# Two narrow cross attentions: the softmax shift as one fp32r pass of two rows, and the weights of two key tiles added on VectorE before one sum

## The edit

The negated maximum is split into a part rounded to fp32r and the rest; the two stand in two columns of `neg_max`, which the existing matmul with the identity turns into rows 0 and 1 of each group of 32 rows of `shift`. Both `shift` and the ones it is multiplied with are now fp32r tiles. VectorE adds the exponentials of the two tiles of a visit into a new tile `e_of_both`, and the sum over keys is one set of matmuls over that tile; a visit with one tile sums as before. VectorE does the addition at the start of its visit, ahead of the reduce of the maxima.

```diff
--- before.py
+++ after.py
@@ -904,6 +904,7 @@
         wH = sb("w_hi", [P, 2, 2 * HD], F32R)
         wL = sb("w_lo", [P, 2, 2 * HD], F32R)
         ones = sb("ones_mat", [P, P])
+        onesR = sb("ones_rounded", [P, P], F32R)
         zeros = sb("zeros", [P, HALF], BF16)
         raw = sb("raw", [P, 2, 2, 2 * P])
         cX = sb("cX", [P, 2, 2, 2 * P], F32R)
@@ -915,8 +916,11 @@
         zc = sb("q_of_pair", [P, 2, KD, 2, SEQ])
         mx = sb("max_parts", [P, 8, VISITS])
         nm = sb("neg_max", [P, 8, 32])
-        sh = sb("shift", [P, KD, P])
+        nH = sb("neg_max_hi", [P, 8], F32R)
+        nmx = sb("neg_max_all", [P, 8])
+        sh = sb("shift", [P, KD, P], F32R)
         e = sb("e", [P, 2, 2, TOK])
+        es = sb("e_of_both", [P, 2, TOK])
         kept = m.xnT[:, 0, 0:2 * KD * P].rearrange("p (x c h q) -> p x c h q", x=2, c=KD, h=2)
         den, num = sb("den", [P, KD, SEQ]), sb("num", [P, KD, SEQ])
         Q = ps("scores", [P, PAIRS, 2, KD, P])
@@ -933,10 +937,11 @@
         kb_ready = sem("kb_ready")
         qb_ready, zc_ready = sem("qb_ready"), sem("zc_ready")
         m_full, m_free = sem("m_full"), sem("m_free")
-        max_ready, sh_ready = sem("max_ready"), sem("sh_ready")
+        max_all_done, max_hi, max_ready, sh_ready = sem("max_all_done"), sem("max_hi"), sem("max_ready"), sem("sh_ready")
         q_full = sem("q_full")
         exp_done = sem("exp_done")
         pooled = sem("pooled")
+        added = sem("added")
         acc_read, kept_both = sem("acc_read"), sem("kept_both")
         num_ready, den_ready = sem("num_ready"), sem("den_ready")
         inverted, divided = sem("inverted"), sem("divided")
@@ -1007,6 +1012,7 @@
             def _(pool):
                 pool.sem_inc(c_lo, 2)
                 nc.gpsimd.memset(ones[:, :], 1.0).then_inc(set_up, 1)
+                nc.gpsimd.memset(onesR[:, :].bitcast(F32), 1.0).then_inc(set_up, 1)
                 nc.gpsimd.memset(zeros[:, :], 0.0).then_inc(set_up, 1)
                 nc.gpsimd.memset(nm[:, :, :], 0.0).then_inc(set_up, 1)
 
@@ -1024,7 +1030,7 @@
                                             qT[:, 0:KD, bass.ds(b * SEQ, SEQ)].unsqueeze(2).to_broadcast(wide),
                                             ALU.mult).then_inc(zc_ready, 1)
 
-                pool.wait_ge(set_up, 4)
+                pool.wait_ge(set_up, 5)
                 masked_q(0, 0)
                 masked_q(1, 1)
                 paired_q(0, 0)
@@ -1047,7 +1053,7 @@
             @block.tensor
             def _(pe):
                 pe.wait_ge(w_ready, 1)
-                pe.wait_ge(set_up, 4)
+                pe.wait_ge(set_up, 5)
 
                 def use_maxima(i, *key):
                     at_least(pe, m_free, uses(i, *key))
@@ -1113,7 +1119,7 @@
                                                  zc[rows, c % 2, ch, :, :].rearrange("p h q -> p (h q)"), start=True, stop=False)
                             for r in range(PAIRS):
                                 rows = slice(r * 32, (r + 1) * 32)
-                                last = nc.tensor.matmul(Q[0:n, r, o, ch, :], ones[rows, 0:n], sh[rows, ch, :],
+                                last = nc.tensor.matmul(Q[0:n, r, o, ch, :], onesR[rows, 0:n], sh[rows, ch, :],
                                                         start=False, stop=True)
                     last.then_inc(q_full, 1)
 
@@ -1135,10 +1141,16 @@
                                 f, pair_at = slice(r * 32, (r + 1) * 32), (ch * PAIRS + r) * P
                                 nc.tensor.matmul(acc[f, 0, ch, :], vf[keys, s, o, ch * P + r * 32:ch * P + (r + 1) * 32],
                                                  e[keys, k % 2, o, pair_at:pair_at + P], start=False, stop=False)
-                            for r in range(PAIRS):
-                                f, pair_at = slice(r * 32, (r + 1) * 32), (ch * PAIRS + r) * P
-                                last = nc.tensor.matmul(acc[f, 1, ch, :], ones[keys, 0:32], e[keys, k % 2, o, pair_at:pair_at + P],
-                                                        start=False, stop=(v0 == VISITS - 1 and ch == KD - 1))
+                    two = n_tiles(v0) == 2
+                    if two:
+                        pe.wait_ge(added, i * (2 * (VISITS - 1)) + (k // VISITS * (VISITS - 1) + v0 + 1))
+                    keys = slice(0, P if two else LAST_TILE)
+                    for ch in range(KD):
+                        for r in range(PAIRS):
+                            f, pair_at = slice(r * 32, (r + 1) * 32), (ch * PAIRS + r) * P
+                            src = es[:, k % 2, pair_at:pair_at + P] if two else e[keys, k % 2, 0, pair_at:pair_at + P]
+                            last = nc.tensor.matmul(acc[f, 1, ch, :], ones[keys, 0:32], src, start=False,
+                                                    stop=(v0 == VISITS - 1 and ch == KD - 1))
                     last.then_inc(pooled, 1)
 
                 def shift_rows(i, c, v):
@@ -1170,7 +1182,7 @@
 
             @block.scalar
             def _(act):
-                act.wait_ge(set_up, 4)
+                act.wait_ge(set_up, 5)
                 nc.scalar.copy(flat(wH[:, :, :]), flat(w[:, :, :])).then_inc(w_hi, 1)
 
                 def split_context(i, c, v, ahead):
@@ -1228,7 +1240,7 @@
                 dve.wait_ge(w_hi, 1)
                 nc.vector.tensor_tensor(flat(wL[:, :, :]), flat(w[:, :, :]), flat(wH[:, :, :]).bitcast(F32),
                                         ALU.subtract).then_inc(w_ready, 1)
-                dve.wait_ge(set_up, 4)
+                dve.wait_ge(set_up, 5)
 
                 def split_context(i, c, v, ahead):
                     if not exists(c, v, ahead):
@@ -1248,9 +1260,25 @@
                                             M[:, :, :].rearrange("p x (y n) -> p (x y) n", y=2)[:, :, 0:width],
                                             AX.X, ALU.max).then_inc(m_free, 1)
 
+                def add_tiles(i, c, v):
+
+                    if n_tiles(v) < 2:
+                        return
+                    s = slot(c, v, 0, 2)
+                    dve.wait_ge(exp_done, tiles_done(i, c, v))
+                    if c * VISITS + v >= 2:
+                        dve.wait_ge(pooled, visit(i, c, v, -1))
+                    nc.vector.tensor_tensor(es[:, s, :], e[:, s, 0, :], e[:, s, 1, :], ALU.add).then_inc(added, 1)
+
                 def max_all(i, c, v):
                     dve.wait_ge(m_free, uses(i, c, v, "m1") + 1)
-                    nc.vector.tensor_reduce(nm[:, :, 0], mx[:, :, :], AX.X, ALU.max, negate=True).then_inc(max_ready, 1)
+                    b = i * 2 + (c + 1)
+                    nc.vector.tensor_reduce(nmx[:, :], mx[:, :, :], AX.X, ALU.max, negate=True).then_inc(max_all_done, 1)
+                    dve.wait_ge(max_all_done, b + 1)
+                    nc.vector.tensor_copy(nH[:, :], nmx[:, :]).then_inc(max_hi, 1)
+                    dve.wait_ge(max_hi, b + 1)
+                    nc.vector.tensor_copy(nm[:, :, 0], nH[:, :].bitcast(F32))
+                    nc.vector.tensor_tensor(nm[:, :, 1], nmx[:, :], nH[:, :].bitcast(F32), ALU.subtract).then_inc(max_ready, 1)
 
                 def shift_out(i, c, v):
                     dve.wait_ge(m_full, uses(i, c, v, "shift") + 1)
@@ -1295,6 +1323,8 @@
                         take_pooled(i, c - 1)
                     if v == 6 and -1 <= c < BATCH - 1:
                         shift_out(i, c, v)
+                    if c >= 0:
+                        add_tiles(i, c, v)
                     max_part(i, c, v, 8, 0)
                     split_context(i, c, v, 11)
                     max_part(i, c, v, 8, 1)
```

## The program it belongs to

```python
def _L2_xattn_ref(x, y, Wq, bq, Wk, bk, Wv, bv, Wo, bo):
    q = _split_heads(x @ Wq + bq)
    k = _split_heads(y @ Wk + bk)
    v = _split_heads(y @ Wv + bv)
    scores = jnp.einsum('bqhd,bkhd->bhqk', q, k) * scale
    weights = jax.nn.softmax(scores, axis=-1)
    out = jnp.einsum('bhqk,bkhd->bqhd', weights, v)
    ...
    return out @ Wo + bo
```

## The kernel as it stood

| | |
|---|---|
| median of 3 runs | 6066.94 us (6058.93 to 6075.73) |
| the profiled execution | 6063.47 us, span 6061.8 us |
| mean granted TensorE clock | 0.92 |
| TensorE matmul busy | 5137.5 us, 85% of the span |
| TensorE weight load busy | 4092.1 us, 68% |
| VectorE busy | 3331.0 us, 55% |
| ScalarE busy | 2513.3 us, 41% |
| GpSimd busy | 1086.7 us, 18% |
| shift matmuls, L1116 | 6656 records, 344.8 us busy, mean 277 ns |
| sums of weights, L1140 | 6656 records of 128 keys, 336.6 us busy, mean 275 ns |
| first and last shift matmul | 3143.1 and 5272.9 us (two layers, with others between) |

### Its profile

One profiled execution on the slowest core, in us unless ns is written; L12 is line 12 of the kernel. 1 busy time (PEld: TensorE's weight loads), 2 busy tenths in 40 slices (PEclk: granted clock), 3 DMA queues, 4 the chain that ended last, 5 costly groups with the idle time before them and its releaser, 6 DMA issues. The chain is left out here.

```text
span 6061.8 us, 130783 instructions
## 1 busy us (share of the span) xinstructions
PE 5137.5 (85%) x50736; PEld 4092.1 (68%) x50736; DVE 3331.0 (55%) x5892; ACT 2513.3 (41%) x4608; POOL 1086.7 (18%) x709
## 2 busy tenths in 40 slices
PE   7999999999644799998789999977898999807999
PEld 4767777776422677776467887856687878706888
DVE  4777777776456444443344444435644444395666
ACT  3545554554212344443335555533355555403333
POOL 2343333333323000000200000012100000002222
PEclk9999999999866899999889999988899999958999
DMA  1111111111000000000011111100111111001111
GB/s 61 42 42 40 42 42 40 41 44 34 11 13 15 35 19 24 25 25 23 18 38 33 34 33 31 35 10 27 44 34 32 33 32 33 15 2 35 47 47 46
DMA packets 116691, 193.45 MB, mean 32 GB/s; under 512 B 13586, under 2 KB 95129, under 8 KB 113178
## 3 DMA queue, kind: packets, MB, share of 16 engines
q1 hardware_dynamic: 112442, 176.22, 9.7%
q0 software_dynamic: 3808, 10.45, 1.0%
HBM read 196.04 MB, written 1.05 MB: 33 GB/s over the span
## 5 line engine op out<-in xcount | busy, mean ns | idle before, releaser
L1247 DVE TENSOR_REDUCE b_max_parts<-b_maxima 128x4 f32<-128x1024 f32 (+1 forms) x448 | 498.2, 1112 | 748.3 <-PE b_maxima L1095 743.6
L540 POOL TENSOR_TENSOR b_e_sum<-b_e_sum,b_e 128x1024 f32<-128x1024 f32 (+1 forms) x176 | 422.3, 2400 | 762.7 <-ACT b_e L742 762.7
L1216 ACT ACTIVATE b_e<-b_scores 128x1024 f32<-128x1024 f32 (+1 forms) x416 | 404.8, 1021 | 322.0 <-PE b_scores L1116 322.0
L841 DVE TENSOR_TENSOR b_eL<-b_e,b_eH 128x1024 fp32r<-128x1024 f32 (+1 forms) x208 | 465.7, 2239 | 124.1 <-ACT b_eH L745 123.1
L742 ACT ACTIVATE b_e<-b_pair 128x1024 f32<-128x1024 f32 (+1 forms) x208 | 213.1, 1025 | 451.0 <-PE b_pair L605 451.0
L1112 PE MATMUL b_scores<-b_q_of_pair,b_keys 32*128 32x128 f32 x6656 | 366.9, 289 | 38.6 <-issue 35.1
L605 PE MATMUL b_pair<-b_qH,b_kHX 128*128 128x512 f32 (+1 forms) x832 | 351.3, 422 | 19.8 <-issue 15.7
L794 DVE TENSOR_REDUCE b_max_parts<-b_pair 128x1 f32<-128x1024 f32 (+1 forms) x256 | 252.3, 988 | 188.0 <-PE b_pair L579 188.0
L1116 PE MATMUL b_scores<-b_shift,b_ones_mat 32*128 32x128 f32 x6656 | 344.8, 277 | 0.0
L1136 PE MATMUL b_acc<-b_e,b_values 128*32 128x128 f32 x6656 | 341.5, 278 | 0.0
L1068 PE MATMUL b_kv<-b_cX,b_w_hi 128*128 128x256 f32 (+1 forms) x896 | 261.7, 303 | 88.8 <-ACT b_values L1202 66.7
(11 more groups left out here) (473 smaller groups left out, 14104.8 us busy)
## 6 DMA issues: line engine op xcount, KB each, us to landing
b_raw<-in_ctx_tiles_dram SPq DMA_DIRECT2D x192, 256.0 KB, 2.8
b_raw<-in_ctx_tiles_dram SPq DMA_DIRECT2D x208, 224.0 KB, 2.5
b_w<-in_l_experts_dram SPq DMA_DIRECT2D x64, 384.0 KB, 3.0
b_ctx_tok<-in_ctok_dram SPq DMA_DIRECT2D x17, 1254.5 KB, 5.4
b_ctx_bf<-in_ctxT_dram POOLq DMA_DIRECT2D x17, 400.2 KB, 4.8
b_w<-in_i_experts_dram SPq DMA_DIRECT2D x17, 384.0 KB, 3.0
b_raw<-in_ctx_tiles_dram SPq DMA_DIRECT2D x32, 128.0 KB, 2.7
b_ctx_bf<-in_ctxT_dram POOLq DMA_DIRECT2D x17, 200.1 KB, 5.5
```

The lines of the kernel that those rows point to most:

```text
L540: nc.gpsimd.tensor_tensor(es[0:KT[n], u, :], es[0:KT[n], u, :], e[0:KT[n], s, :], ALU.add).then_inc(es_added, 1)
L841: nc.vector.tensor_tensor(eL[r, s, :], e[r, s, :], eH[r, s, :].bitcast(F32), ALU.subtract).then_inc(eL_ready, 1)
L1216: nc.scalar.activation(e[0:n, s, o, :].rearrange("p (c r n) -> p r c n", c=KD, r=PAIRS), Q[0:n, :, o, :, :], ACT.Exp).then_inc(exp_done, 1)
L1247: nc.vector.tensor_reduce(mx[:, half * 4:half * 4 + 4, (v + ahead) % VISITS], M[:, :, :].rearrange("p x (y n) -> p (x y) n", y=2)[:, :, 0: ...
```

## Measured

The kernel now needs 1.5% less time.

| | before | after |
|---|---|---|
| median | 6066.82 us (6058.93 to 6075.73, 4 runs) | 5979.0 us (5974.74 to 5984.44, 4 runs) |
| ratio, 95% interval | | 0.9853 (0.9842 to 0.9865) |
| span of the profiled run | 6061.8 us | 5978.6 us |
| granted TensorE clock, 3200 to 3900 us | 0.98 | 0.94 |

The account below looks back on a forecast made before the run. The prediction took TensorE to set the pace in the two narrow attentions. Visit gains less losses came to 3.1 us per batch, times 16 batches and two layers: 100 us, giving 5968 us, range 5915 to 6035.

Parts of the forecast that it names:

- The shift: TensorE's four shift matmuls on four row groups: 0.22 us becomes 0.11, saving 0.44 us per two-tile visit, 0.22 per one-tile visit.
- The sums: Sums of weights on TensorE: four groups become two in six visits of seven, another 0.44 us.
- The way to slower: Rival: fp32r passes on row groups don't run together, 0.45 us a group, about 6160 us; chance of slower 0.09.
- Hidden in visits 3 to 5: VectorE's addition fits the 1.31 us between exponentials and first reduce; these visits gain 2.6 us per batch.
- GpSimd in visits 1 and 2: VectorE's addition collides with GpSimd, the late reduce holds TensorE: 1.15 us given back in visit 2, 0.5 in visit 1.
- Visit 0: The addition ahead of the reduce TensorE waits for takes that visit's gain and 0.2 us more.

## Afterwards

### Why the forecast was right, and where it was not

The forecast was 5968 us with a range of 5915 to 6035; the kernel took 5979.0, against 6066.8 before. The gain is TensorE's: in a steady two-tile visit its queue is shorter by some 0.9 us, while the new addition on VectorE is hidden. That gain is cut by one visit in seven, visit 0 of a batch, so much that the kernel is no faster than with the fp32r shift alone (5979.4 us). There the forecast was far too mild. (A visit is a step over two tiles of 128 keys, numbered 0 to 6 in a batch; its length is read from the start of its first exponential to that of the next.)

**The shift (forecast: 0.22 us for four matmuls becomes 0.11).** Right in kind. The four fp32r passes on four row groups do run together: a group steps by 0.14 us, and a score group with its shift group by 0.34 in place of 0.44. So each pair saves 0.10 us where 0.11 was forecast, and the block of all scores and shifts of a visit went from 2.00 to 1.50 us, 0.50 where 0.44 was forecast. The way to slower, passes that run one after another at 0.45 us a group, did not happen. With the shift alone the kernel took 5979.4 us, 0.9848 of before (0.9831 to 0.9864).

**The sums (forecast: 0.44 us in six visits of seven).** Pooling with its sums went from 1.88 us to 1.45, so 0.43.

**Hidden in visits 3 to 5 (forecast: 2.6 us gained there and 0.65 in visit 6, 3.25 in all).** Measured by the starts of the exponentials, visits 3 to 6 gained 3.1 us (29.85 to 26.78): visit 3 gained 0.92, visits 5 and 6 together 1.68, where 1.52 was forecast. (ScalarE starts visit 6's exponential without an idle moment, so how those two share the gain is not TensorE's doing.) Visit 4 has the miss: it gained 0.47, not 0.87. It projects the values of one tile only, so its first maxima are full sooner, and VectorE is still adding. VectorE's timeline there, with TensorE's maxima:

```profile
3339.09 0.61 PE L1101 MATMUL b_maxima<-b_keys_bf,b_q_bf 128*128 128x256 bf16 x4
3339.12 1.23 DVE L1271 TENSOR_TENSOR b_e_of_both<-b_e 128x1024 f32<-128x1024 f32 x1 [2.34 <-ACT b_e L1228]
3340.26 1.22 DVE L1259 TENSOR_REDUCE b_max_parts<-b_maxima 128x4 f32<-128x1024 f32 x1
...
3341.54 0.61 PE L1101 MATMUL b_maxima<-b_keys_bf,b_q_bf 128*128 128x256 bf16 x4 [0.31 <-DVE b_max_parts L1259]
```

**GpSimd in visits 1 and 2 (forecast: the addition slows from 1.2 to 2.5 us beside it, and 0.5 and 1.15 us are given back).** Wrong: nothing was given back. All 192 additions took 1216 to 1227 ns. The one that slowed was GpSimd, whose masking went from a median of 2372 ns to 3317, and its shorter operation in visit 1 from 738 to 1660. Visit 2 gained 0.93 us in full. The timeline of visit 2 shows who came first:

```profile
3325.34 1.23 DVE L1271 TENSOR_TENSOR b_e_of_both<-b_e 128x1024 f32<-128x1024 f32 x1 [2.34 <-ACT b_e L1228]
3325.48 3.32 POOL L1022 TENSOR_TENSOR b_q_bf<-b_own_head,feat_T 128x1024 bf16<-128x1024 f32 x1 [5.46 <-ACT b_e L1228]
...
3326.56 1.23 DVE L1259 TENSOR_REDUCE b_max_parts<-b_maxima 128x4 f32<-128x1024 f32 x1
3327.70 1.25 DVE L1250 TENSOR_TENSOR b_cL<-b_raw,b_cX 128x128 fp32r<-128x128 f32 x1
```

Both wait for the same exponential; VectorE starts 0.14 us earlier and runs at its own pace, GpSimd ends about 0.95 us late. VectorE's next operation with two SBUF inputs, a small one of 0.29 us elsewhere, then takes 1.25 us and ends about when GpSimd does (3328.95 and 3328.80). The reduce between them, from PSUM, is not slowed. The Trainium skill, "SBUF — State Buffer", section "Who interferes with whom" and the part on the two sides before it, says that the two engines share one port pair as an exclusive lock: whichever starts first has it for its whole instruction, the other is blocked, and a tensor_tensor with both inputs in SBUF takes part. The trace agrees, with 1.23 us against 3.32. The forecast took a median of 2.50 us from a place where GpSimd is the first, by 1 us in these lines of the kernel before, and carried it to one where it is the second:

```profile
605.41 2.42 POOL L540 TENSOR_TENSOR b_e_sum<-b_e_sum,b_e 128x1024 f32<-128x1024 f32 x1 [4.11 <-ACT b_e L742]
606.37 2.54 DVE L841 TENSOR_TENSOR b_eL<-b_e,b_eH 128x1024 fp32r<-128x1024 f32 x1
```

**Visit 0 (forecast: 0.2 us lost).** Wrong in size, and this is the main loss. The addition stands on VectorE between the old batch's results and the reduce that TensorE waits for. The forecast had that queue: the wait went from 1.34 to 2.48 us, and from the first score of visit 0 to that of visit 1 it took 9.18 us in place of 8.53, 0.65 more. The forecast put 0.2 there, although a chain on VectorE that begins 0.5 us sooner and gets 1.23 us longer gives 0.7. What it did not have at all is the clock. After the wait of 2.48 us, with TensorE idle, the granted clock was 0.50 between 3366 and 3368 us, which is the level of 1.2 GHz, and 0.73 in the 2 us behind it; after the wait of 1.34 us in the same batch before the change it stayed at 1.00, that is 2.4 GHz. Visits 0 and 1 together went from 16.6 to 18.0 us. With the wait filled with matmuls of zeros the clock stayed at 1.00 and the two visits took 16.35 us, so the clock costs 1.6 us in such a batch. The kernel took 5938.9 us, 40 less than with the stall, but only 25.5 of them are the clock's: by the profiled runs another 11 us lie in layer 9, in the stretches around the loop boundaries (66.4 to 55.6 us for five), where no matmul of zeros stands. The Trainium skill, "TensorE: Matmul & The Clock Gate", section "What's actually happening", has the throttled level as the default that activity releases; the filled stall agrees, since work that computes nothing kept the clock at 1.00.

With the addition of visit 0 put behind the reduces, the kernel took 5921.9 us, 57 less than the change as made: that is queue and clock together, and the stretches around the loop boundaries have no part in it (130.8 and 131.0 us). The addition and single sum alone took 6071.6 us, 1.0006 of before (0.9993 to 1.0019): what that half gains elsewhere it gives back in visit 0 and in the slow clock behind it (in the profiled run some 8 us more, made up by shorter stretches around the loop boundaries than the edit accounts for). On top of the shift that half is a draw: the shift alone gives the whole 88 us, and the other half adds nothing only because of where one addition in six stands.

**Why the sum still came out.** Two steps missed in opposite directions. The collision with GpSimd was charged 1.15 + 0.5 = 1.65 us per batch and cost nothing; the clock was charged nothing and cost 1.6 (18.0 less 16.35) in batches where it fell. The queue of visit 0 was charged 0.2 and cost 0.65. That the forecast of 3.1 us per batch met a measured 2.7 (54.4 to 51.7) is in this part luck: the misses have nothing to do with each other. Nor did all of a batch's gain arrive at the loop boundaries: a visit 6 without a boundary got 1.27 us shorter, the ten with one only 0.3 us each, which is some 10 us of the 100 forecast.

Left open: why the clock falls behind some waits and not behind others. Of the 18 batches of the two layers that start behind no loop boundary (the first and the last of each layer left out), the clock fell to 0.50 in or behind the wait in 16 after the change (waits of 2.36 to 2.64 us) and in none with the stall filled (0.83 to 1.11 us of idling left). It fell behind the short wait too: in 1 of 18 in the kernel before (timeline, then window),

```profile
4520.29 0.89 PE L1095 MATMUL b_maxima<-b_keys_bf,b_q_bf 128*128 128x256 bf16 x4 [1.34 <-DVE b_max_parts L1247]
...
4521.00:4523.00 2.00, 2.00 (x37) 0.50 0.26 72
```

and in 2 of 18 with the addition of visit 0 put behind the reduces, after waits of 1.34 and 1.35 us. So the longer stall is what makes the fall frequent, and its length alone does not decide it: two waits of 2.48 us, one in each layer, passed without one. In batches behind a loop boundary the wait was 1.56 us and visit 1 took 7.04, so nothing was lost behind it there. What decides between these cases was not tried.

### What to carry to other kernels

When work moves from a busy engine to an idle one, look for the one place in the loop where the idle engine is on the path: its mean load (VectorE 55% here) hides it, and the position of a single operation in its queue was worth 57 us. A stall of the matmul engine costs its length and can cost the clock behind it, here 1.6 us for a stall of 2.48, so price a stall that grows by the granted clock after it, and order the queue so that what the matmuls wait for comes first. When two engines contend for a port, a mean from elsewhere in the kernel is no price: ask which of the two starts first. And part a measured gain by stretches of the trace before it is put down to one cause: of the 40 us that the filled stall gave, 11 came from stretches that were not touched.

### What the runs showed of the hardware

- fp32r matmuls with a contraction of 32 rows run together on four row groups: 0.14 us for four of 128 columns, where one on the full array steps by 0.11.
- With a stall of 2.36 to 2.64 us the granted clock fell to 0.50 in 16 of 18 batches; with one of 1.23 to 1.48 us it fell in 1 of 18 in the kernel before and in 2 of 18 with the addition moved. With seven bf16 matmuls of zeros in the stall it stayed at 1.00 in all 18, and visits 0 and 1 took 16.35 us in place of 18.0.
- A VectorE addition of 128x1024 that started 0.14 us ahead of GpSimd kept its 1.23 us; GpSimd's operation grew from 2.37 to 3.32 us.
